# Attention features formed by VectorE straight from the projections in PSUM, in a graph layer on one core

### Which function is being tuned?

```python
xn = _layernorm(x, axis=-1)
# gnn:
msgs = edge_val[:, None] * X[edge_col]
h = jax.ops.segment_sum(msgs, edge_row, num_segments=N_NODES)   # then h @ W.T + b
# mix (linear attention, H = 8 heads of 32):
qkv = jnp.einsum('nfc,oc->nfo', x, Wqkv)
q, k, v = jnp.split(qkv, 3, axis=-1)
...
q = jax.nn.elu(q) + 1.0        # = relu(q) + exp(-relu(-q))
k = jax.nn.elu(k) + 1.0
kv = jnp.einsum('nshd,nshm->nhmd', k, v)
ksum = jnp.sum(k, axis=1)
z = 1.0 / (jnp.einsum('nlhd,nhd->nlh', q, ksum) + EPS_ATTN)
t = jnp.einsum('nlhd,nhmd,nlh->nlhm', q, kv, z)
...
x = x + _L0_gnn_ref(...) + _L0_mix_ref(...)[0]
x = x + _L0_ffn_ref(...)[0]
```

### What does the change do?

A feature is relu(p) + exp(-relu(-p)) of a projection p. Before, ScalarE writes relu(-p) to NK or NQ, relu(p) to KR or QR, and the exponential to EXK or EQ, and VectorE adds two buffers in SBUF. After it, ScalarE leaves out relu(p), and VectorE forms max(p, 0) + exp in one scalar_tensor_tensor that reads p in PSUM: one instruction for each slot of the keys (two banks), one for the queries. The buffers QR and KR go. TensorE's next query projection, which writes the bank that VectorE now reads, waits for QT and no longer for EQ.

```diff
-        QR = sb("QR", [P, CC, 2 * P])
-        KR = sb("KR", [P, 2, C])
...
                     if s == slots[-1]:
                         nk.then_inc(nk_ready, 1)
-                    act.activation(KR[:, s, :], bank[2 + s][:, 0:C], ACT.Relu)
                     act.copy(VX[:, s, :, 0:P], bank[2 + s][:, C:2 * C].rearrange("p (c n) -> p c n", n=P))
...
                 act.activation(NQ[:, :, 0:n], q, ACT.Relu, scale=-1.0).then_inc(nq_ready, 1)
-                act.activation(QR[:, :, 0:n], q, ACT.Relu)
...
             def a_feature(i, slots):
-                m = len(slots)
                 dve.wait_ge(ek_ready, i + 1)
                 if i:
                     dve.wait_ge(kvacc_done, i)
-                V.tensor_tensor(KS[:, 0:m, :], KR[:, 0:m, :], EXK[:, 0:m, :], ALU.add).then_inc(ks_ready, 1)
+                for s in slots:
+                    ins = V.scalar_tensor_tensor(out=KS[:, s, :], in0=bank[2 + s][:, 0:C], scalar=0.0, in1=EXK[:, s, :],
+                                                 op0=ALU.max, op1=ALU.add)
+                ins.then_inc(ks_ready, 1)
                 n = len(slots) * P
                 dve.wait_ge(eq_ready, i + 1)
-                V.tensor_tensor(QT[:, :, toks(2 * i, n)], QR[:, :, 0:n], EQ[:, :, 0:n], ALU.add).then_inc(qt_ready, 1)
+                q = bank[5][:, :].rearrange("p (c n) -> p c n", c=CC)[:, :, 0:n]
+                V.scalar_tensor_tensor(out=QT[:, :, toks(2 * i, n)], in0=q, scalar=0.0, in1=EQ[:, :, 0:n],
+                                       op0=ALU.max, op1=ALU.add).then_inc(qt_ready, 1)
...
                 if i:
-                    pe.wait_ge(eq_ready, i)
+                    pe.wait_ge(qt_ready, i)
```

### Where does the old version spend its time?

How to read it: one execution, slowest core, us unless ns; L and a number is a source line. 1 busy time by engine, 2 the same in 40 slices (tenths; PEclk the granted TensorE clock), 3 DMA queues, 4 the chain that set the end, 5 groups by cost and what they waited for, 6 DMA issues and landing times.

```text
span 1112.3 us, 14961 instructions
## 1 busy us (share of the span) xinstructions
PE 815.0 (73%) x4284; PEld 646.5 (58%) x4284; DVE 708.4 (64%) x1957; ACT 373.2 (34%) x905; POOL 582.4 (52%) x633
## 2 busy tenths in 40 slices
PE   0577699974677676685664786666676787899997
PEld 0453689963454454454443654555555564799997
DVE  7999888841445454454444566666666577867685
ACT  0450799931121111111112222222222125666552
POOL 2382344426666666666664656666666540143342
PEclk9899899996888888888887878888888899999999
DMA  7120000003233333333332323333222450100000
GB/s 226 38 80 0 1 1 0 0 15 99 85 111 92 109 105 99 113 90 114 91 113 71 100 76 110 90 90 87 85 85 86 84 58 1 48 20 25 25 25 26
DMA packets 39156, 77.23 MB, mean 69 GB/s; under 512 B 9859, under 2 KB 22584, under 8 KB 39096
## 3 DMA queue, kind: packets, MB, share of 16 engines
q0 software_dynamic: 21312, 58.22, 19.4%
q1 hardware_dynamic: 17784, 18.29, 5.2%
HBM read 70.00 MB, written 6.48 MB: 69 GB/s over the span
## 4 chain that ended last, share of the span: by engine, by line
PE 35%; another core or an unknown queue 22%; DVE 19%; issue 15%; ACT 5%; DMA 1%; DVEq 1%; POOL 1%; SPq 0%; POOLq 0%; ACTq 0%
PE bank L1632 12%; PE bank L1419 9%; PE bank L1456 8%; DVE X L1026 7%; DVE SC L863 1%; DVE SEL L1014 1%; DMA X<-in_x 1%; PE bank L1349 1%; DVE SLOT L951 1%; PE bank L1425 1%; PE bank L1426 1%; DVE ST L828 1%; PE bank L1601 1%; PE bank L1554 1%
## 5 line engine op out<-in xcount | busy, mean ns | idle before, releaser
L546 POOL DMA_INDIRECT RING<-xg_rows,SIX x444 | 429.4, 967 | 247.2 <-issue 121.3
L1456 PE MATMUL bank<-RING,SEL 128*128 128x256 f32 x888 | 273.9, 453 | 187.7 <-DVE X L1026 154.3
L1026 DVE TENSOR_TENSOR X<-bank,X 128x256 f32 x444 | 186.7, 420 | 301.6 <-remote 199.2
L1456 PEld LDWEIGHTS bank<-RING,SEL 128*128 128x128 f32 x888 | 187.2, 224 | 254.1 <-DVE X L1026 186.3
L1014 DVE TENSOR_SCALAR SEL<-iota,SLO,SW 128x128 f32<-128x128 f32 x444 | 152.2, 345 | 0.0
L1419 PEld LDWEIGHTS bank<-OI,AS 128*128 128x128 f32 x832 | 97.6, 196 | 14.9 <-DVE AS L983 9.8
L1419 PE MATMUL bank<-OI,AS 128*128 128x128 f32 x832 | 97.8, 279 | 9.1 <-DVE AS L983 9.1
L533 POOL TENSOR_TENSOR AS<-LH,EPC 128x832 f32<-128x832 f32 x32 | 50.0, 1582 | 88.8 <-DVE LH L975 88.8
L626 ACT ACTIVATE LD<-iota,LANE 128x128 f32<-128x128 f32 x208 | 62.5, 387 | 43.5 <-DVE LANE L963 43.1
L667 ACT ACTIVATE NK<-bank 128x256 f32<-128x256 f32 x25 | 9.7, 390 | 165.9 <-remote 138.7
L790 ACT ACTIVATE HF<-bank,FB 128x256 f32<-128x256 f32 (+1 forms) x104 | 49.5, 476 | 39.4 <-PE bank L1632 35.6
(11 more groups left out here) (259 smaller groups left out, 1527.2 us busy)
## 6 DMA issues: line engine op xcount, KB each, us to landing
RING<-xg_rows,SIX POOLq DMA_INDIRECT x444
FW1A<-in_exp_w SPq DMA_DIRECT2D x8, 512.0 KB
X<-in_x SPq DMA_DIRECT2D x1, 3200.0 KB, 13.9
xg_rows<-XGS SPq DMA_DIRECT2D x12, 256.0 KB, 2.1
out<-YO SPq DMA_DIRECT2D x24, 128.0 KB, 1.7
FW<-in_exp_w SPq DMA_DIRECT2D x2, 512.0 KB, 4.4
QKVW<-in_qkv_wT SPq DMA_DIRECT2D x1, 768.0 KB
GW<-in_gnn_wT SPq DMA_DIRECT2D x1, 256.0 KB, 14.1
```

The lines of the kernel that those rows point to most:

```text
L546: pool.indirect_dma_start(RING[:, at, :], None, xg_dram, bass.IndirectOffsetOnAxis(ap=SIX[:, c:c + 1], axis=0)).then_inc(gathered[at // HA ...
L1026: V.tensor_tensor(xt, bank[6 + pair % 2][:, half * C:(half + 1) * C], xt, ALU.add).then_inc(x_added, 1)
L1456: ins = T.matmul(bank[6 + pair % 2][:, u * C:(u + 1) * C], SEL[:, t % 2, k, :], RING[:, h * HAND + k, :], start=True, stop=True)
```

### What were the times without the change?

| what | value |
|---|---|
| time, median of 3 runs | 1109.01 us (1107.09 to 1111.89) |
| profiled execution | 1114.05 us, its span 1112.3 us |
| TensorE busy | 815.0 us (73%) |
| VectorE busy | 708.4 us (64%) |
| GpSimd busy | 582.4 us (52%) |
| ScalarE busy | 373.2 us (34%) |
| gathers (line 546) | 444, 429.4 us busy |
| granted clock of TensorE | 0.882 of full speed |

### Faster or slower?

The kernel now needs 0.68% more time.

The changed kernel is slower. It takes 1117.07 us (median of 10 runs, 1113.35 to 1121.36) against 1109.99 us of the kernel before in the same series (10 runs, 1107.09 to 1112.33): ratio 1.0068, 95% interval 1.0049 to 1.0088. The profiled execution of after took 1114.9 us, with a span of 1113.1 us. So the traces are compared by stretch and not by their totals.

What follows compares the result with a forecast made beforehand. Gather pace and TensorE's order were taken to share the first loop's period; -0.5 (ScalarE's copies), +1 (VectorE) and -3 us (gathers) made about -2.5 us, so 1106.5 us, between 1101 and 1112; within 0.5% had 0.69.

Steps and rivals of the forecast that it cites:

- the stretched gathers: First loop: the gather beside KS and QT takes up to 1.95 us instead of 0.94, about 7 us over the loop.
- the 3 us stall: First loop, once a round: GpSimd waits about 3 us for ring slots that TensorE has still to free.
- a term of -3 us: First loop: about 7 us of gather stretching goes if the new form stretches none; roughly half shows, -3 us.
- The rival that was named: New form stretches gathers for longer, extra 0.3 us a round stands in the slot-freeing burst: 1114 us; slower had 0.09.
- VectorE's cost: KS and QT by scalar_tensor_tensor out of PSUM: about 0.3 us more a round, 4 us in all, +1 us showing.
- The share that VectorE's time has in the period: A quarter of VectorE's added 4 us may show, since VectorE limits only the catching-up burst: +1 us.
- they stand off the path in ordinary rounds: Removing three ScalarE relu copies, near 1.4 us a round, gains nothing there: EXK ends 3.2 us before VectorE reaches KS.
- The half microsecond in the last round: Last, one-slot round, where VectorE waits 5.58 us for EXK: fewer copies give about 0.5 us in all.

### Why was the prediction wrong: the wait in the gather ring was taken for a buffer that only shrinks?

**What was forecast.** About 2.5 us less, 1106.5 us, most likely within half a per cent. The kernel became slower by 0.68% (0.49 to 0.88%), 1117.07 against 1109.99 us, and the time lies above the range given.

**The main cause.** In the loop that the change touches, GpSimd issues 18 gathers a round into a ring of 18 slots in SBUF, out of which TensorE multiplies them, and now waits about twice a round for a slot instead of once. Over twelve rounds the waits of over 0.8 us went from 12 (33.5 us) to 23 (47.8 us), while the gathers themselves became 6.4 us shorter. Before, VectorE's two adds with both operands in SBUF held up one gather a round by 0.5 to 1.0 us. Reading one operand from PSUM took that delay away, GpSimd came earlier to the first hand of the next round (a hand is six gathers, a third of a round), and had no word yet that TensorE had read them. The decisive run puts the delay back and changes no instruction of VectorE, ScalarE or TensorE: a memset of 0.54 us in GpSimd's queue in each of the first 12 rounds brought the changed kernel from 1116.46 us (ratio 1.0052 to before, 1.0030 to 1.0074) to 1111.67 us, where the kernel before stood on the same chip (1111.72 us; ratio 1.0006, 0.9985 to 1.0026), with 17 waits instead of 25. The granted clock of TensorE does not explain the loss: from 290 to 592 us it was 0.85 before, 0.84 in the changed kernel, and 0.88 in two of the slowest, the changed kernel with ScalarE's copies put back and the one with one more VectorE add from PSUM.

**What the waits wait for.** It is mostly not TensorE's work but the word of it. In the changed kernel's twelve rounds, 13 of the 23 waits are for slots of the first or third hand, and TensorE's row for the product had ended 4.8 to 8.0 us before the gather ahead of the wait had. In the trace, TensorE's semaphore updates (the signals by which an engine tells the others that it is done) come 0.01 us after the end of their matmul row as long as GpSimd has issued at most six gathers since its last wait (over all ten traces, 71 of 809 come more than 0.5 us late), and late from the seventh gather on (634 of 676, by up to 14.8 us). VectorE, idle meanwhile, waits for the same word, and TensorE then for VectorE's add (8.7 and 8.3 us in one round of the changed kernel with ScalarE's copies put back). Once GpSimd stops, the word is there after some 2.5 to 3 us, which is the length of most waits. So a slot read long ago still costs a full wait. This is read from the traces; no run took it apart.

**The step that failed.** The prediction had seen the stretched gathers (0.94 to 1.95 us), sized them (7 us over the loop) and was right that the new form would not stretch them: their excess over 0.945 us fell from 7.2 to 0.8 us. Then it let half of that show, "as the 3 us stall takes up the rest": a term of -3 us. The step took the wait for a slot, read as TensorE still having to free it, as slack that absorbs a gain and at worst leaves nothing. In place of -3 us it measured +14.3 us of waiting against -6.4 us of gathers. In most rounds a second wait, often of some 2.7 us, appeared once GpSimd was early at the ring's first hand, so a gain of half a microsecond was paid for with more than itself.

**The rival that was named was another.** The way to a slower kernel was given as the new form stretching gathers for longer, with VectorE's added time in the burst that frees the ring, 1114 us. The time came near it, the mechanism did not: in the twelve rounds no gather of the changed kernel took over 1.01 us, and with the new form put in but both operands left in SBUF the kernel took 1114.3 us against 1116.2 us of before on that chip (0.9981, 0.9961 to 1.0002).

**VectorE's cost was sized too high.** It was put at 0.3 us a round from a scalar_tensor_tensor of 480 ns for 256 columns. With a constant as the scalar it takes 414 ns, and from the start of the key features to the next add are 1.26 us against 1.21 us. That term was near 0.6 us instead of 4. The share that VectorE's time has in the period was in turn set too low, at a quarter: 0.6 us more a round, 7.8 us in all, cost 5.2 us with an idle add in SBUF and 7.9 us with one from PSUM.

**ScalarE's copies are no cause.** That they stand off the path in ordinary rounds is in line with the runs: with the copies put back into the changed kernel the loss stayed, 1.0093 (1.0068 to 1.0118). The half microsecond in the last round could not be seen: there VectorE now reached the key features at 594.23 us, after the exponential was ready, since the hand ahead of them came in at 593.6 instead of 584.2 us. Whether the missing copies help can't be told with certainty: the changed kernel with them is 0.93% over before on one chip, without them 0.68 and 0.52% in two other series, and the two weren't run side by side.

**The keys or the queries alone suffice.** With the keys alone in PSUM the kernel was 0.78% slower, with the queries alone 0.52%. A loss that doesn't add up from its parts fits a shift of phases better than a cost for each instruction, though no run tests that by itself. With the keys alone TensorE's wait stays as it was, so the moved wait of its query projection isn't needed for the loss. The half-changed kernel with the keys kept an add in SBUF, and from the second of the twelve rounds on it stretched no gather (mean 945 ns): the add now mostly started 0.4 us after a gather did and ended before the next one, and in these traces only gathers that start while such an add still runs are held up (one that started 0.14 us before its end was not).

On that last point the Trainium skill, "SBUF — State Buffer", section "Who interferes with whom", says that a VectorE instruction with two SBUF inputs contends with a GpSimd instruction that reads SBUF, and that one with at most one SBUF input, outside the 2-port perf modes, does not. The traces here agree: in the kernel before, the gather, which reads its indices in SBUF, takes 1.39 to 1.95 us where it starts with 0.57 us or more of the adds of two SBUF buffers still to run, and in the changed kernel 0.95 us beside the same feature with one operand in PSUM.

**What stays open.** The single waits are rarely short: most lie between 2.5 and 3.3 us, and with ScalarE's copies back they are 2.65 to 2.82 us, twice a round, for eleven rounds on end. That the word of TensorE's work is late is on record; what holds it up was not tested. Nor was it settled why the wait at the start of the second loop shrank from 8.08 to 4.38 us (it lies between 3.3 and 8.8 us over the ten traces), nor how much of the 7 us between the medians arises behind the loop, as each kernel has one trace and that of before is slow there. The count of waits alone doesn't give the time either: with the new form and both operands in SBUF it was 18 in twelve rounds, which took 317.8 us, and that kernel was no slower than before. The attempt to restore the stretch by an add in SBUF stretched one gather in twelve rounds, so the stretch itself was not put back from VectorE's side; only its delay was, on GpSimd.

### What carries over to other kernels?

In a ring whose slots are handed back by another engine, a wait is not slack: ask which slot the faster producer will ask for first, and whether the word that the consumer has read it is there by then, before booking a saving on the producer. Taking a small delay away can move two engines into a rhythm with one wait more in most rounds, as here from 12 to 23 waits in twelve rounds; a deliberate pause on the producer is a cheap experiment that shows it. Count the waits per round and their length in the trace of before, and treat a saving ahead of a wait as open in sign.

### What did the runs show of the hardware that was not expected?

In the first loop TensorE's rows run ahead of what other engines see. In the kernel before, the key and value projections of a round stand at 447.64 us, and ScalarE, which needs the first of them, starts at 457.57 us; the second view is ScalarE's.

```profile
447.64 3.60 PE L1481 MATMUL bank<-QKVW,XT 128*128 128x512 f32 x8
```

```profile
457.57 0.38 ACT L667 ACTIVATE NK<-bank 128x256 f32<-128x256 f32 x1 [12.91 <-remote]
```

In the changed kernel VectorE's add came up to 10.1 us after the end that the matmul rows give for its product, in the stretches in which VectorE is otherwise idle, and within 0.2 us of it in others. The Trainium skill, "Perfetto Trace Analysis", section "Per-instruction lifecycle: what the profiler-reported window actually captures", says that the end of a matmul is estimated from its size. The estimate is not where these gaps come from: where an update is not late, it comes 0.01 us behind the estimated end (median of 780). The late ones are late updates. In a round of the kernel before, TensorE's row of the key and value projections starts at 398.06 us and those of its next products end by 405.92 us; the updates of five different products, the first of them ended by its row at 400.75 us, then come within 0.3 us, and three engines go on at once:

```profile
398.06 4.41 PE L1481 MATMUL bank<-QKVW,XT 128*128 128x512 f32 x8
402.30 1.89 PE L1488 MATMUL bank<-XT,QKVW 128*128 128x256 f32 x8
404.03 1.89 PE L1456 MATMUL bank<-RING,SEL 128*128 128x256 f32 x8
```

```profile
407.84 0.38 ACT L667 ACTIVATE NK<-bank 128x256 f32<-128x256 f32 x1 [14.34 <-remote]
```

```profile
408.07 0.42 DVE L1026 TENSOR_TENSOR X<-bank,X 128x256 f32 x1 [4.56 <-remote]
```

GpSimd's gather follows at 408.21 us, after its wait of 3.20 us. No update of VectorE or ScalarE came over 0.5 us late, in the loop or before it, and none of TensorE's in the 240 us ahead of the gathers (133 in each trace). In the loop they are late behind a seventh gather issued without a wait, as counted above. A wait on TensorE is therefore better read from the engine that waits.

A scalar_tensor_tensor of 256 columns out of PSUM took 414 ns with a constant as its scalar and 480 ns in the kernel's other line, where the scalar is a column in SBUF.
